# Per-bank first norm on one ScalarE table, early first queries and keys, identity multiplies in TensorE's waits

**Trace summary.** How to read it: one execution, slowest core, us unless ns; L and a number is a source line. 1 busy time by engine, 2 the same in 40 slices (tenths; PEclk the granted TensorE clock), 3 DMA queues, 4 the chain that set the end, 5 groups by cost and what they waited for, 6 DMA issues and landing times. The chain is left out here.

```text
span 1097.3 us, 24506 instructions
## 1 busy us (share of the span) xinstructions
PE 1027.7 (94%) x8864; PEld 731.4 (67%) x8864; DVE 762.3 (69%) x3657; ACT 510.6 (47%) x1101; POOL 409.7 (37%) x555
## 2 busy tenths in 40 slices
PE   5897999999999699779999999999999999999978
PEld 3434888888887343356777777777777777677743
DVE  2686999999998423456767676767776676767445
ACT  2475776776776201133433434343443434343346
POOL 0054666766666200011323333232323233332328
PEclk9899999999999699959999999999999999999979
DMA  8000000000000000000000000000000000000025
GB/s 177 2 0 2 3 2 3 2 3 3 2 3 2 1 1 1 10 1 2 1 1 1 1 1 1 1 1 1 1 1 1 1 1 1 1 1 1 1 56 174
DMA packets 14044, 12.99 MB, mean 12 GB/s; under 512 B 3300, under 2 KB 11748, under 8 KB 13924
## 3 DMA queue, kind: packets, MB, share of 16 engines
q1 hardware_dynamic: 12548, 10.84, 4.0%
q10 hardware_dynamic: 1376, 0.59, 0.3%
HBM read 5.14 MB, written 4.19 MB: 9 GB/s over the span
## 5 line engine op out<-in xcount | busy, mean ns | idle before, releaser
L1615 PE MATMUL quad<-theta,nat 128*128 128x512 f32 x512 | 240.8, 593 | 0.0
L738 POOL TENSOR_TENSOR nat<-nat,arena 128x512 f32<-128x512 f32 x128 | 131.4, 1048 | 48.2 <-DVE arena L793 48.2
L1623 PEld LDWEIGHTS quad<-flat 128*128 128x128 f32 x768 | 104.3, 190 | 46.9 <-ACT flat L1409 24.1
L1615 PEld LDWEIGHTS quad<-theta,nat 128*128 128x128 f32 x512 | 87.5, 191 | 61.7 <-issue 61.7
L1623 PE MATMUL quad<-flat 128*128 128x128 f32 x768 | 124.6, 285 | 2.1 <-ACT flat L1409 1.0
L793 DVE CUSTOM_DVE_ANT_0 nat<-quad,arena 128x128 f32<-128x128 f32 x512 | 112.7, 286 | 6.4 <-PE quad L881 6.4
L1409 ACT ACTIVATE flat<-quad 128x256 f32<-128x256 f32 x192 | 73.4, 383 | 74.5 <-PE quad L1623 58.0
L755 ACT ACTIVATE nat<-pair 128x512 f32<-128x512 f32 x128 | 69.5, 596 | 66.5 <-PE pair L889 66.5
L1366 POOL COPY img<-flat 64x256 f32<-64x256 f32 x63 | 25.0, 398 | 186.2 <-DVE nat L1524 171.7
L760 ACT ACTIVATE nat<-nat 128x512 f32<-128x512 f32 x128 | 77.0, 630 | 4.0 <-POOL nat L738 4.0
L1531 DVE MAX8 arena<-nat 128x8 f32<-128x128 f32 x128 | 28.0, 281 | 71.3 <-ACT nat L1445 71.3
(11 more groups left out here) (386 smaller groups left out, 2300.7 us busy)
## 6 DMA issues: line engine op xcount, KB each, us to landing
out<-nat SPq DMA_DIRECT2D x16, 256.0 KB, 2.0
flat<-img SPq DMA_DIRECT2D x2, 640.0 KB, 8.6
flat<-img SPq DMA_DIRECT2D x1, 512.0 KB, 4.9
const<-in_constants ACTq DMA_DIRECT2D x1, 400.5 KB, 3.1
flat<-img SPq DMA_DIRECT2D x1, 256.0 KB, 3.1
arena<-in_L_conv_Ws SPq DMA_DIRECT2D x1, 240.0 KB
nat<-in_x SPq DMA_DIRECT2D x4, 0.2 KB, 12.1
arena<-in_L_conv_Wq ACTq DMA_DIRECT2D x1, 32.0 KB, 6.5
```

Of the source, the lines that this page charges most:

```text
L738: pool.tensor_tensor(scored, scored, of_head(least[b], h).broadcast_to([128, ROWS, L]), ALU.subtract).then_inc(lowered, 1)
L1615: return pe.matmul(m.quad[:, n, :], vT[:, col(n)], m.theta[:, part, :], start=(part == 0), stop=False, skip_group_check=True)
L1623: last = pe.matmul(m.quad[:, row, place * C:(place + 2) * C], a8[g % 2][:, col(row)], zs[half][k % 2][:, n, :], start=False, stop=(k == 2) ...
```

**Timings so far.**

| what | value |
| --- | --- |
| median of 3 runs | 1100.49 us (1098.49 to 1101.67) |
| the profiled execution's own time | 1099.39 us |
| its span, first to last instruction | 1097.3 us |
| TensorE busy | 1027.7 us (94%) |
| VectorE, ScalarE, GpSimd busy | 762.3, 510.6, 409.7 us |
| mean granted TensorE clock | 0.967 of full speed |

**Task.**

```python
x = x + pair_attention(_gn(x), gamma, beta, Wq, Wk, Wv, Wb, Wg, bg, Wo, bo)   # 128 rows of 128, 4 heads of 32
x = x + window_attention_and_3x3_conv(_gn(x), ...)
x = x + graph_ode(_gn(x), theta_w, alpha_raw, 8)
x = x + equivariant_mix(_gn(x), Ws, Wm, bm)

def _gn(v, G=32, eps=1e-05):            # v is (1, 128, 128, 64)
    g = v.reshape(B_, H_, W_, G, C_ // G)
    m = jnp.mean(g, axis=(1, 2, 4), keepdims=True)
    s = jnp.var(g, axis=(1, 2, 4), keepdims=True)
    return ((g - m) / jnp.sqrt(s + eps)).reshape(v.shape)

def pair_attention(pair, ...):
    x = _layernorm(pair, gamma, beta)   # over the 64 channels of each position
    q, k, v = x @ Wq * SCALING, x @ Wk, x @ Wv
    bias = x @ Wb;  gate = jax.nn.sigmoid(x @ Wg + bg)
    attn = jax.nn.softmax(einsum('bijhd,bikhd->bijkh', q, k) + bias[:, None], axis=-2)
    return (gate * einsum('bijkh,bikhd->bijhd', attn, v)) @ Wo + bo
```

**Patch.**

`keep_clock` multiplies the 128 x 128 identity by itself a stated number of times, into a PSUM bank that is free there. It is called at the end of the loading block, in `group_norm`, at the ends of the norm, of the attention and of layers 1 and 2, and in the first step of layer 2. `layer0_norm` takes Exp right after Ln of each bank, with one table that holds both, loaded at its start; GpSimd multiplies 14 banks and VectorE two; the first two bias chunks are made within the loop. The first queries and keys are projected and copied in `layer0_norm`. In layer 1, a one-column weight is broadcast to 128 columns.

```diff
+    def keep_clock(self, pe, bank, times):
+
+        ident = self.k("ident", 128)
+        for _ in range(times):
+            pe.matmul(bank[:, 0:128], ident, ident, start=True, stop=True)
...
             turn_banks(at_bank, BANKS)
+            m.keep_clock(pe, m.bank[4], 6)
...
+            m.keep_clock(pe, m.bank[7], 2 if layer % 2 == 0 else 4)
             pe.wait_ge(S("mean"), layer + 1)
             pe.matmul(acc[0:rows, 0:1], alike, mv[:, 0:1], start=True, stop=True).then_inc(S("group_mean"), 1)
+            m.keep_clock(pe, m.bank[7], 2)
             pe.wait_ge(S("var"), layer + 1)
             pe.matmul(acc[0:rows, 1:2], alike, e, start=True, stop=True).then_inc(S("group_var"), 1)
+            m.keep_clock(pe, m.bank[7], 3)
 
...
+def attention_tiles(m):
+
+
+    m.arena_at = HEADS * L
+    m.qT, m.kT, m.v, m.th = ([m.take(CH) for _ in range(2)] for _ in range(4))
+    qk_made, q_ready, k_ready = m.sem("l0_qk_made"), m.sem("l0_q_ready"), m.sem("l0_k_ready")
+    low, high = m.quad[:, 0, :], m.quad[:, 1, :]
+
+    def project_qk(pe, g):
+        cols = slice(2 * g * L, (2 * g + 2) * L)
+        for w, into in ((0, slice(0, 256)), (1, slice(256, 512))):
+            for bank, part in ((low, slice(0, C)), (high, slice(C, 128))):
+                last = pe.matmul(bank[:, into], m.w0[part, w * 128:(w + 1) * 128], m.z[part, cols], start=True, stop=True)
+        last.then_inc(qk_made, 1)
+
+    def keep_qk_first(act, which):
+        if which == 0:
+            act.wait_ge(qk_made, 1)
+        t, into, ready = ((m.qT[0], slice(0, 256), q_ready), (m.kT[0], slice(256, 512), k_ready))[which]
+        act.activation(t.rearrange("p (h x) -> p h x", h=2), m.quad[:, 0:2, into], ACT.Identity,
+                       bias=m.qkg_bias[:, which:which + 1]).then_inc(ready, 1)
+
+    m.project_qk, m.keep_qk_first = project_qk, keep_qk_first
...
-    m.arena_at = m.after_powers
+    attention_tiles(m)
+    m.arena_at = max(m.arena_at, m.after_powers)
...
-    BATCH_ENDS = (6, 11, BANKS)
-    POOL_SCALES = (*range(8), 12, 14)
-    VECTOR_SCALES = (8, 9, 10, 11, 13, 15)
-    THIRD = 8
+    VECTOR_SCALES = (13, 15)
+    POOL_SCALES = tuple(q for q in range(BANKS) if q not in VECTOR_SCALES)
+    CHUNK_AT = (8, 12)
+    TURN_AT = (10, 14)
...
-    var_bank = [m.quad[:, p % 2 if p < 6 else (0, 1, 3)[p % 3], :] for p in range(BANKS)]
+    var_bank = [m.quad[:, p % 2, :] for p in range(BANKS)]
...
-            done = 0
+            def keep_raw(chunk):
+                act.wait_ge(raw_made, chunk + 1)
+                if chunk >= 2:
+                    act.wait_ge(bias_made, chunk - 1)
+                act.activation(bias_raw[chunk % 2], m.quad[:, 2 + chunk % 2, :], ACT.Copy).then_inc(raw_kept, 1)
+
+            act.preload_act_table_set("natural_log_exp_and_others")
             for p in range(BANKS):
                 act.wait_ge(var_made, p + 1)
                 act.activation(rstd(p), var_bank[p], ACT.Ln, bias=m.eps[:, :]).then_inc(logged, 1)
+                act.wait_ge(logged, p + 1)
+                act.activation(rstd(p), rstd(p), ACT.Exp, scale=-0.5).then_inc(rstd_ready, 1)
                 if p == 0:
                     for at in range(2):
                         act.wait_ge(early_made, at + 1)
                         act.activation(m.pw[:, 17 + 8 * at:25 + 8 * at, :], m.quad[:, 2 + at, :].rearrange("p (j e) -> p j e", e=C),
                                        ACT.Copy).then_inc(last_kept, 1)
-                if p + 1 in BATCH_ENDS:
-                    act.wait_ge(logged, p + 1)
-                    for n in range(done, p + 1):
-                        act.activation(rstd(n), rstd(n), ACT.Exp, scale=-0.5).then_inc(rstd_ready, 1)
-                    done = p + 1
-            for chunk in (2, 3):
-                act.wait_ge(raw_made, chunk + 1)
-                act.wait_ge(bias_made, chunk - 1)
-                act.activation(bias_raw[chunk % 2], m.quad[:, 2 + chunk % 2, :], ACT.Copy).then_inc(late_raw_kept, 1)
+                for chunk, q in enumerate(CHUNK_AT):
+                    if p == q - LAG and chunk < 2:
+                        keep_raw(chunk)
+            m.keep_qk_first(act, 0)
+            keep_raw(3)
+            m.keep_qk_first(act, 1)
+            act.preload_act_table_set("exp_and_others")
...
+            def bias_of(chunk):
+                pe.wait_ge(z_ready, sum(q < 4 * (chunk + 1) for q in POOL_SCALES))
+                if chunk == 3:
+                    pe.wait_ge(late_z_ready, len(VECTOR_SCALES))
+                if chunk >= 2:
+                    pe.wait_ge(bias_kept, chunk - 1)
+                elif chunk == 0:
+                    pe.wait_ge(early_kept, 2)
+                for t in range(4):
+                    last = pe.matmul(m.quad[32 * t:32 * (t + 1), 2 + chunk % 2, :], m.w0b[:, :], m.z[:, cols(4 * chunk + t)],
+                                     start=True, stop=True, skip_group_check=True)
+                last.then_inc(raw_made, 1)
+
+            def turn_bias(chunk):
+                pe.wait_ge(raw_kept, chunk + 1)
+                for pair in range(4):
+                    last = pe.transpose(m.quad[:, 2 + chunk % 2, pair * L:(pair + 1) * L], bias_raw[chunk % 2][:, pair * L:(pair + 1) * L], ident)
+                last.then_inc(bias_made, 1)
...
-                    if p >= 9:
-                        pe.wait_ge(logged, p - 2)
-                    elif p == THIRD:
-                        pe.wait_ge(early_kept, 2)
-                    elif p >= 2:
+                    if p >= 2:
                         pe.wait_ge(logged, p - 1)
...
-            pe.wait_ge(z_ready, 4)
-            bias_of(0)
-            pe.wait_ge(z_ready, 8)
-            pe.wait_ge(logged, BANKS - 1)
-            bias_of(1)
-            pe.wait_ge(raw_kept, 1)
-            turn_bias(0)
-            pe.wait_ge(raw_kept, 2)
-            turn_bias(1)
-            pe.wait_ge(late_z_ready, 4)
-            pe.wait_ge(bias_kept, 1)
+                for chunk, at in enumerate(CHUNK_AT):
+                    if q == at:
+                        bias_of(chunk)
+                for chunk, at in enumerate(TURN_AT):
+                    if q == at:
+                        turn_bias(chunk)
             bias_of(2)
-            pe.wait_ge(late_z_ready, len(VECTOR_SCALES))
-            pe.wait_ge(z_ready, len(POOL_SCALES))
-            pe.wait_ge(bias_kept, 2)
+            pe.wait_ge(logged, BANKS)
+            m.project_qk(pe, 0)
+            turn_bias(2)
+            m.keep_clock(pe, m.bank[0], 2)
             bias_of(3)
-            pe.wait_ge(late_raw_kept, 1)
-            turn_bias(2)
-            pe.wait_ge(late_raw_kept, 2)
+            m.keep_clock(pe, m.bank[0], 2)
             turn_bias(3)
+            m.keep_clock(pe, m.bank[0], 3)
...
-            keep_raw(1)
-            keep_bias(0)
+                if q == 12:
+                    keep_bias(0)
             keep_bias(1)
-            for q in VECTOR_SCALES[3:]:
-                scale(q)
+            scale(VECTOR_SCALES[0])
+            keep_raw(2)
+            scale(VECTOR_SCALES[1])
             keep_bias(2)
             keep_bias(3)
...
-            keep_qk(0)
...
-            project_qk(0)
...
+                    if not past:
+                        m.keep_clock(pe, m.bank[7], 4)
...
+                    if not past:
+                        m.keep_clock(pe, m.bank[7], 5)
...
+            m.keep_clock(pe, m.bank[7], 6)
...
-            pe.matmul(B[4][C:C + 1, :], fold[:, 128:129], m.taps1[:, 0:512], start=True, stop=True)
-            pe.matmul(B[5][C:C + 1, 0:C], fold[:, 128:129], m.taps1[:, 512:TAPS * C], start=True, stop=True).then_inc(S("row_made"), 1)
...
+            fold_row = fold[:, 128:129].broadcast_to([C + 1, 128])
+            pe.matmul(B[4][:, :], fold_row, m.taps1[:, 0:512], start=True, stop=True)
+            pe.matmul(B[5][:, 0:C], fold_row, m.taps1[:, 512:TAPS * C], start=True, stop=True).then_inc(S("row_made"), 1)
...
+            m.keep_clock(pe, B[7], 13)
...
                 if s == 0:
+                    m.keep_clock(pe, B[1], 6)
...
+                if s == 0:
+                    m.keep_clock(pe, B[1], 13)
                 if p is not None:
...
+                if s == 0:
+                    m.keep_clock(pe, B[1], 9)
+            m.keep_clock(pe, m.quad[:, 0, :], 11)
```

More of the change, by code:

```diff
@@ L472, in layer0_norm @@
     late_z_ready, centre_kept = S("late_z_ready"), S("centre_kept")
-    raw_made, raw_kept, late_raw_kept, bias_made, bias_kept = map(S, "raw_made raw_kept late_raw_kept bias_made bias_kept".split())
+    raw_made, raw_kept, bias_made, bias_kept = map(S, "raw_made raw_kept bias_made bias_kept".split())
     early_made, early_kept = S("early_made"), S("early_kept")
@@ L613, in keep_centre, with keep_raw @@
                 dve.tensor_tensor(squares[q % 4], m.z[:, cols(q)], m.z[:, cols(q)], ALU.mult).then_inc(squared, 1)
+            def keep_raw(chunk):
+                dve.wait_ge(raw_made, chunk + 1)
```

(23 more changed lines are left out.)

**After the run.** The changed kernel took 1083.20 us, the median of 4 runs (1082.88 to 1084.53), against 1101.08 us (1098.49 to 1103.51) for the kernel before on the same chip. The profiled execution has a span of 1081.1 us in place of 1097.3, and a mean granted clock of 0.985 in place of 0.967.

A forecast was written before the change was run, and what follows sets the result against it. The prediction took the serial end of the first norm and TensorE at half clock around each group norm to bound the kernel. It summed 1100.5 - 5 - 8.5 = 1087 us, with a range of 1077 to 1097 us.

The forecast's parts named there:

- 5 us from the first norm's end: First norm and attention's start: Exp sooner (about 2 us), fewer VectorE multiplies (about 1.5), early projection (about 1.5); sum 5 us.
- the way to a slower time that the prediction named: Too few multiplies to hold the clock delay real matmuls, and GpSimd's 14 multiplies slow VectorE: 1104 us; slower, chance 0.03.
- The last Exp about 2 us sooner: First norm: with Exp right after each Ln, the last Exp ends about 2 us sooner, despite two bias chunks entering the loop.
- One multiply in place of three, 1.5 us: First norm's end: one VectorE multiply remains instead of three, about 1.5 us less.
- the three terms: First norm's 5 us: last Exp about 2 us sooner, fewer VectorE multiplies about 1.5, early projection and copies about 1.5.
- the queries' and keys': Attention's start: projecting and copying the first queries and keys early takes about 1.5 us off.
- Half of 17 us for the clock: TensorE-bound work at 0.50 clock would halve, 17 us over the norms; half counted for VectorE waits and weights' DMA: 8.5 us.
- 4.5 us at layer 3's start: After 1060 us: 9 us of TensorE-bound work at half clock would halve, giving 4.5 us.
- 5 us in layer 2's first step: Chain from 461 to 488 us: some 10 us of TensorE-bound work at half clock would halve, giving 5 us.
- 2.36 of 6 us: Before 383 us: about 12 us of TensorE-bound work at half clock would halve, giving 6 us.

**Why the prediction was right, and where its sizes were off.**

The prediction said 1087 us (1077 to 1097), as 5 us from the first norm's end and 8.5 us from the clock at the four norms. Measured were 1083.2 us. The direction and the range held, and the clock is a cause as forecast. The first norm's part came out smaller and the clock's larger, so the two misses partly cancel, and that is luck: in the profiles they leave 1.2 of the 4 us by which the sum was short. Of the rest 1.5 us lie in the loading, and 1.1 us are the profiled executions' distance from the medians.

**The main cause** is the clock. It carries 11 to 12 of the 17.6 us. With every identity multiply taken out of the changed kernel, it took 1094.3 us instead of 1083.2, and the clock fell to 0.50 at the norms again; with the multiplies (and layer 1's broadcast row) added to the old norm, the kernel took 1090.5 us against 1099.8 before. Layer 3's start shows it best, from its norm's first operation to GpSimd's first add: 9.24 to 9.26 us in the four kernels with multiplies of 128 columns, whose clock was 1.00 there, and 13.05 and 13.06 us in the two without multiplies, at 0.50. The Trainium skill, "TensorE: Matmul & The Clock Gate", Part 1, says that "the default state is throttled, and activity releases the throttle"; the kernel before agrees: TensorE was nearly idle at the attention's end (0.49 of 2.00 us busy at 362 us), its clock was 0.50 from 366 us on, and it was 1.00 again at 384 us, with TensorE busy throughout from 372 us.

**Instructions alone did not hold the clock.** With the same number of multiplies of one column each, the clock was at 0.50 through layer 2's first step and layer 3's start, as with none, and the kernel took 1106.1 us. This is the way to a slower time that the prediction named (multiplies that do not hold the clock and delay the matmuls behind them, 1104 us): it is real, and multiplies of 128 columns are not safe from it. In the changed kernel's profile they held the clock through the first norm and layer 3's start, but it fell at layer 1's start and for 4 us in layer 2's first step, where the 13 multiplies ended just in time. With ten more multiplies at layer 1's start those 13 took 5.17 us at 0.50 and started a real matmul 1.3 us late.

**Step by step.**
- "The last Exp about 2 us sooner": from the first centred bank to the last Exp's end it was 38.67 us before and 37.12 after, so 1.55 us sooner. Taking Exp bank by bank removes four of six table loads of 1.28 us, but not even the 1.55 are the rewrite's alone. With the clock at 1.00 from the norm's start the old norm needed 38.27 us and the rewritten one 37.12. With the clock at 0.50 in the first banks the old one needed 38.67 and the rewritten one 38.64 without multiplies and 38.71 with late queries and keys. So by these profiles the rewrite gave about 1.1 us here at full clock and nothing at half. A further part of the prediction's slower case did come about: with GpSimd multiplying 14 banks in place of 10, VectorE's squares took 1050 ns a bank in place of 908, 2.3 us over the 16 banks. How much of the missing gain this is, or the two bias chunks that moved into the loop, no run separates.
- "One multiply in place of three, 1.5 us": with the early queries and keys, the way from the last Exp to the first score went from 9.70 to 7.40 us. With the queries and keys put back at the attention's start it was 8.62, so 1.2 us are the queries' and keys' (1.5 predicted), and 1.1 us go to the rest of the rewrite behind the last Exp, in which the multiplies were not tested alone. As read from the profiles before and after, each of the three terms is about a quarter too large: 3.85 us in place of 5.
- "Half of 17 us for the clock" is the mis-sized term: 8.5 us forecast, 10.9 measured in the profiles over the four norms (1.34, 2.36, 3.38 and 3.79; layer 1's 2.36 includes its broadcast row). Taking half everywhere was too little for layers 2 and 3. The forecast halved 4.5 us at layer 3's start and 5 us in layer 2's first step; 3.79 and 3.38 came. At layer 3's start two groups of matmuls alone gave 1.94 us of the 3.79 (1.98 to 1.08 and 2.40 to 1.36 us).
- Layer 1 gave 2.36 of 6 us, less than the half counted. The clock still fell, at about 367 us, behind a wait of 1.3 us that the change had left empty. With ten more multiplies in that wait the profiled run held 1.00 and layer 1 took 88.9 us in place of 92.2; over all its runs that kernel took 1083.3 us, no less than the changed kernel, and in the profiled one the 3.3 us were lost again in the loading, the attention and layer 2.
- 1.46 us of the profile's difference lie in the loading stage; that stage lasted 37.15 to 40.60 us in four kernels that share its code, and none of it is credited.

**What to carry to other kernels.**

Look at the granted clock by stretch, not at its mean: a serial chain between two dense stages left TensorE idle here, and the work behind it then ran at half clock. Filling those waits with 128-column multiplies into a free PSUM bank gave about 1% here; size each filler to end before the wait does, at half clock too (the same 26 passes took 3.07 us at 1.00 and 5.17 at 0.50), and check in the trace that the clock really holds, because a filler that fails to hold it delays the real matmul. Price what such a change gives stretch by stretch, from TensorE's share in the chain there.

**What the runs showed of the hardware that was not expected.**

- A busy TensorE in the profile is not a sign that the clock holds: with one-column multiplies it was busy 5.00 of 5.00 us at 0.50 for three windows running. In the changed kernel, too, it was 0.55 from 462 to 464 us with TensorE busy 2.00 of 2.00 us, and it fell to 0.50 at 398 us with TensorE busy throughout (2.00 of 2.00 us in each window from 394 to 400 us), behind 32 passes of a one-row, one-column matmul (3.9 us at L1297 and L1300).
- The same multiplies do not hold the clock in every run: at the first norm it was 1.00 in three profiles of kernels that have them, and 0.50 from 40 to 46 us in a fourth. The first centred bank came 4.77 us behind the aggregate in all three, and 5.99 us in the fourth. In layer 2's first step it was the other way round: the fourth stayed at 1.00 there, and the three fell (windows of 0.50 to 0.59).
- A switch of ScalarE's table cost 1.28 us, with the next activation at once behind it (81.73 + 1.28, then 83.02). The Trainium skill, "ScalarE: Activation LUTs", section "What ACT_TABLE_LOAD costs", counts a drain beside the load, 2.66 us in all; here the load begins 0.02 us behind the activation before it (81.02 + 0.69, then 81.73), and nothing else stands between the two. The measurement decides: 1.28 us a switch in this kernel.
